# Second attention: query parts in bf16, stacked by transfers within SBUF, and a new order of the phase

### What is the reference?

```python
h = (x - mu) * rsqrt(var + EPS) * ln_w + ln_b
q = h @ w_q
k, v = split(h @ w_kv)
q, k = _rope(q, theta), _rope(k, theta)
qk = einsum('bhkd,bhqd->bhkq', q, k) * HD ** -0.5
t = 1.0 + qk + 0.5 * qk * qk          # Taylor softmax
attn = t / sum(t, axis=-1)
x = _layernorm(x + (attn @ v) @ w_o)
```

### What was edited?

The rotated queries are no longer multiplied in float32. VectorE splits each chunk of QR into three bf16 parts whose sum is QR (`part_q`: cast, subtract, cast, subtract), SyncE copies them with 12 transfers a chunk (32 rows of one part each) from SBUF to SBUF so that the three parts of one quarter of the rows lie in 96 rows, and a form is one bf16 product with 96 rows. The float32 forms used 64 rows of the array, and the forms of the two row halves stood in alternation (`UP`). All five lists of the phase are new; the query work now runs up to two batches ahead. The core of the diff:

```diff
-        self.forms = s.sb("forms", [P, 2, 2, P])
+        self.forms = s.sb("forms", [P, 2, P])
+        self.forms16 = s.sb("forms16", [PARTS * P // 4, 2, P], BF16)
...
-        su.then_wait(nc.gpsimd.tensor_copy(forms[:, 1, :, :], forms[:, 0, :, :]))
+        su.then_wait(nc.gpsimd.tensor_copy(self.forms16[:, :, :], forms[0:PARTS * P // 4, :, :]))
...
+            @block.sync
+            def _(sp):
+                for c in range(CHUNKS):
+                    sp.wait_ge(q_parted, c + 1)
+                    reach(sp, formed, PH * (c - 1))
+                    for q in range(QUARTERS):
+                        reach(sp, stacked[q], 16 * PARTS * c)
+                        for part in range(PARTS):
+                            sp.dma_start(QS[part * ROWS:(part + 1) * ROWS, c % 2, q, :], QP[q * ROWS:(q + 1) * ROWS, c % 2, part, :])\
+                                .then_inc(stacked[q], 16)
...
                     pool.wait_ge(q_spun, m.c + 1)
-                    reach(pool, formed, PH * (m.c - 1))
+                    reach(pool, q_rest, m.c - 1)
...
-                    run(b, (power_in, 0, 2), (add_q, 0, 1), (add_k, 0, 1), (square_k, 0, 1), (add_q, 1, 1), (power_in, 1, 2), (add_k, 1, 1),
-                        (square_k, 1, 1), (power_out, 0, 0), (power_out, 1, 0))
-                for b in range(-1, B):
+                    run(b, (add_q, 1, 1), (add_k, 0, 1), (square_k, 0, 1), (power_out, 1, -1), (power_in, 0, 3),
+                        (add_q, 0, 2), (add_k, 1, 1), (square_k, 1, 1), (power_out, 0, 0), (power_in, 1, 3))
+                for b in range(-2, B + 1):
...
-                    if n == 0:
-                        pe.wait_ge(q_ready, m.c + 1)
+                    quarter, par = n // 2, n % 2
+                    if par == 0:
+                        pe.wait_ge(stacked[quarter], 16 * PARTS * (m.c + 1))
                     reach(pe, ft_ready, PH * m.c + n - 1)
-                    quarter, par = UP[n] // 2, UP[n] % 2
-                    rows = slice(64 * (quarter // 2), 64 * (quarter // 2) + 64)
-                    nc.tensor.matmul(pF[n % 2][:, :], kept.forms[rows, quarter % 2, par, :], QR[rows, m.u, :], start=True, stop=True).then_inc(formed, 1)
+                    nc.tensor.matmul(pF[n % 2][:, :], kept.forms16[:, par, :], QS[:, m.u, quarter, :], start=True, stop=True).then_inc(formed, 1)
...
-                    run(b, (turn_h, 0, 1), (make_q, 0, 1), (make_kv, 0, 1), (turn_h, 1, 1), (read_out, 0, 0, 0), (form, 0, 1, 0),
-                        (turn_out, 0, 0, 0), (read_out, 0, 0, 1), (make_kv, 1, 1), (turn_out, 0, 0, 1), (form, 0, 1, 1), (form, 0, 1, 2),
-                        (make_q, 1, 1), (form, 0, 1, 3), (form, 0, 1, 4), (form, 0, 1, 5), (read_out, 1, 0, 0), (form, 0, 1, 6),
-                        (form, 0, 1, 7), (turn_a, 0, 0), (read_out, 1, 0, 1), (form, 1, 1, 0), (form, 1, 1, 1), (turn_out, 1, 0, 0),
-                        (form, 1, 1, 2), (project, 0, 0), (form, 1, 1, 3), (turn_out, 1, 0, 1), (form, 1, 1, 4), (gather, 0, 1),
-                        (turn_a, 1, 0), (form, 1, 1, 5), (form, 1, 1, 6), (project, 1, 0), (gather, 1, 1), (form, 1, 1, 7),
-                        (turn_z, 0, 1), (mix_z, 0, 1))
-                for b in range(-1, B):
+                    run(b, (make_q, 1, 1), (turn_z, 0, 0), (make_kv, 0, 1), (mix_z, 0, 0), (read_out, 0, 0, 0), (form, 0, 1, 0),
+                        (read_out, 0, 0, 1), (form, 0, 1, 1), (turn_out, 0, 0, 0), (form, 0, 1, 2), (turn_out, 0, 0, 1), (form, 0, 1, 3),
+                        (turn_h, 0, 2), (form, 0, 1, 4), (make_kv, 1, 1), (form, 0, 1, 5), (turn_a, 0, 0), (form, 0, 1, 6),
+                        (project, 0, 0), (form, 0, 1, 7),
+                        (make_q, 0, 2), (gather, 0, 1), (read_out, 1, 0, 0), (form, 1, 1, 0), (read_out, 1, 0, 1), (form, 1, 1, 1),
+                        (turn_out, 1, 0, 0), (form, 1, 1, 2), (turn_out, 1, 0, 1), (form, 1, 1, 3), (turn_h, 1, 2), (form, 1, 1, 4),
+                        (turn_a, 1, 0), (form, 1, 1, 5), (project, 1, 0), (form, 1, 1, 6), (gather, 1, 1), (form, 1, 1, 7))
+                for b in range(-2, B):
...
-                    run(b, (take_h, 0, 1), (take_out, 0, 0, 0), (take_v, 0, 1), (take_h, 1, 1), (take_out, 0, 0, 1), (take_form, 0, 1, 0),
-                        (take_form, 0, 1, 1), (take_form, 0, 1, 2), (take_form, 0, 1, 3), (take_form, 0, 1, 4), (take_form, 0, 1, 5),
-                        (take_out, 1, 0, 0), (take_form, 0, 1, 6), (take_form, 0, 1, 7), (take_a, 0, 0), (take_form, 1, 1, 0),
-                        (take_form, 1, 1, 1), (take_out, 1, 0, 1), (take_form, 1, 1, 2), (take_form, 1, 1, 3), (norm_in, 0, 2),
-                        (take_form, 1, 1, 4), (take_v, 1, 1), (take_a, 1, 0), (norm_in, 1, 2), (take_form, 1, 1, 5),
-                        (take_form, 1, 1, 6), (norm_out, 0, 0), (take_z, 0, 1), (take_form, 1, 1, 7), (take_zt, 0, 1), (norm_out, 1, 0))
-                for b in range(-1, B):
+                    run(b, (take_z, 0, 0), (norm_in, 1, 2), (take_zt, 0, 0), (norm_out, 1, -1), (take_v, 0, 1), (take_out, 0, 0, 0),
+                        (take_form, 0, 1, 0), (take_out, 0, 0, 1), (take_form, 0, 1, 1), (take_form, 0, 1, 2), (take_form, 0, 1, 3),
+                        (take_h, 0, 2), (take_form, 0, 1, 4), (take_form, 0, 1, 5), (take_a, 0, 0), (take_v, 1, 1), (take_form, 0, 1, 6),
+                        (take_form, 0, 1, 7),
+                        (norm_in, 0, 3), (take_out, 1, 0, 0), (take_form, 1, 1, 0), (take_out, 1, 0, 1), (norm_out, 0, 0), (take_form, 1, 1, 1),
+                        (take_form, 1, 1, 2), (take_form, 1, 1, 3), (take_h, 1, 2), (take_form, 1, 1, 4), (take_a, 1, 0),
+                        (take_form, 1, 1, 5), (take_form, 1, 1, 6), (take_form, 1, 1, 7))
+                for b in range(-2, B + 1):
...
+                def part_q(m):
+                    dve.wait_ge(q_ready, m.c + 1)
+                    for q in range(QUARTERS):
+                        reach(dve, stacked[q], 16 * PARTS * (m.c - 1))
+                    parts = QP[:, m.u]
+                    nc.vector.tensor_copy(parts[:, 0, :], QR[:, m.u]).then_inc(q_high, 1)
+                    dve.wait_ge(q_high, m.c + 1)
+                    nc.vector.tensor_tensor(R[:, :], QR[:, m.u], parts[:, 0, :], ALU.subtract).then_inc(q_rest, 1)
+                    dve.wait_ge(q_rest, m.c + 1)
+                    nc.vector.tensor_copy(parts[:, 1, :], R[:, :]).then_inc(q_mid, 1)
+                    dve.wait_ge(q_mid, m.c + 1)
+                    nc.vector.tensor_tensor(parts[:, 2, :], R[:, :], parts[:, 1, :], ALU.subtract).then_inc(q_parted, 1)
...
-                    run(b, (stats_in, 0, 2), (spin_q, 0, 1), (spin_k, 0, 1), (stats_in, 1, 2), (divide, 0, 0, 0), (divide, 0, 0, 1),
-                        (shift_in_by, 0, 2), (spin_q, 1, 1), (spin_k, 1, 1), (divide, 1, 0, 0), (add_x, 0, 0), (shift_in_by, 1, 2),
-                        (divide, 1, 0, 1), (stats_out, 0, 0), (add_x, 1, 0), (shift_out_by, 0, 0), (stats_out, 1, 0),
-                        (shift_out_by, 1, 0), (take_mixed, 0, 1))
-                for b in range(-1, B):
+                    run(b, (spin_q, 1, 1), (stats_out, 1, -1), (spin_k, 0, 1), (take_mixed, 0, 0), (shift_out_by, 1, -1), (part_q, 1, 1),
+                        (stats_in, 0, 3), (divide, 0, 0, 0), (divide, 0, 0, 1), (shift_in_by, 0, 3), (add_x, 0, 0),
+                        (spin_q, 0, 2), (stats_out, 0, 0), (spin_k, 1, 1), (part_q, 0, 2), (shift_out_by, 0, 0), (stats_in, 1, 3),
+                        (divide, 1, 0, 0), (divide, 1, 0, 1), (shift_in_by, 1, 3), (add_x, 1, 0))
+                for b in range(-2, B + 1):
```

More of the change, by code:

```diff
@@ L47 @@
 GB = B // GROUPS
+PARTS = 3
 class Step:
@@ L337, in build_forms @@
         su.done(nc.gpsimd.memset(half[:, :], 0.5))
-        su.done(nc.gpsimd.memset(forms[:, :, :, :], 0.0))
+        su.done(nc.gpsimd.memset(forms[:, :, :], 0.0))
         su.done(nc.gpsimd.memset(source[:, :], 0.0))
@@ L344, in build_forms @@
             e = pick[:, H * par:H * par + H].rearrange("p (r d) -> p r d", r=2)
-            u = forms[:, 0, par, 0:2 * F].rearrange("p (r f) -> p r f", r=2)
+            u = forms[:, par, 0:2 * F].rearrange("p (r f) -> p r f", r=2)
             for r in range(2):
@@ L359, in build_forms @@
         w = source[:, 0:2 * F].rearrange("p (r f) -> p r f", r=2)
-        u = forms[:, 0, 0, 0:2 * F].rearrange("p (r f) -> p r f", r=2)
+        u = forms[:, 0, 0:2 * F].rearrange("p (r f) -> p r f", r=2)
         cut = [pick[:, k:k + 2].rearrange("p (r f) -> p r f", f=1) for k in (16, 18)]
@@ L373, in build_forms @@
         su.then_wait(nc.gpsimd.tensor_tensor(w[:, :, 44:45], w[:, :, 44:45], tmp[:, :, 0:1], ALU.add))
-        for quarter in range(4):
-            rows = slice(32 * quarter, 32 * quarter + 32)
-            su.then_wait(nc.gpsimd.memset(forms[rows, 1 - quarter % 2, :, :], 0.0))
```

(32 more changed lines are left out.)

### Where does the old version spend its time?

The page is one execution under the profiler, slowest core; times in us unless marked ns, Lnnn a source line. Parts: engine busy times, 40 slices in busy tenths (PEclk is TensorE's granted clock), DMA queues, the critical chain, the costliest instruction groups (busy, mean ns, idle before and its releaser), DMA issues. The chain is left out here.

```text
span 1700.8 us, 40999 instructions
## 1 busy us (share of the span) xinstructions
PE 1573.2 (92%) x14986; PEld 805.6 (47%) x14986; DVE 1392.4 (82%) x2956; ACT 1182.9 (70%) x2452; POOL 800.1 (47%) x621
## 2 busy tenths in 40 slices
PE   6699999999999999979999998999999989799897
PEld 4122223222222322245676765667677755444454
DVE  6799999999999999668999996689999968443355
ACT  6188888888888888856788874278887744555421
POOL 3512222222222214339888891388888825654301
PEclk9599999999999999999999999999999999999999
DMA  6104110000000000111223222222242222000001
GB/s 190 53 25 138 35 42 21 21 20 21 20 21 21 22 22 17 50 58 45 60 56 81 62 56 67 73 56 56 57 98 60 52 58 68 1 1 2 1 19 32
DMA packets 125210, 79.10 MB, mean 47 GB/s; under 512 B 51438, under 2 KB 111904, under 8 KB 124758
## 3 DMA queue, kind: packets, MB, share of 16 engines
q1 hardware_dynamic: 122774, 75.24, 16.9%
q10 hardware_dynamic: 1152, 0.71, 0.2%
q0 software_dynamic: 1088, 0.55, 0.1%
HBM read 42.65 MB, written 16.79 MB: 35 GB/s over the span
## 5 line engine op out<-in xcount | busy, mean ns | idle before, releaser
L1263 DVE TENSOR_REDUCE hd_top<-kept_pair 128x1 f32<-128x512 f32 x1024 | 624.0, 682 | 32.5 <-PE kept_pair L1094 32.2
L1231 ACT ACTIVATE hd_E<-kept_pair 128x1024 f32<-128x1024 f32 x512 | 524.5, 1025 | 87.9 <-PE kept_pair L1110 66.5
L1094 PE MATMUL kept_pair<-l_K,l_Q 48*128 48x512 bf16 x1024 | 343.1, 396 | 19.0 <-PEq L474 14.2
L1127 PE MATMUL kept_pair<-hd_E,l_V 128*32 128x256 f32 x4096 | 328.1, 392 | 18.0 <-ACT hd_O L1206 17.8
L1110 PE MATMUL kept_pair<-l_Q,l_K 50*128 50x512 bf16 x1024 | 310.8, 384 | 1.0 <-ACT hd_E L1231 0.9
L1038 POOL TENSOR_TENSOR hd_inv<-hd_OS,hd_minus 128x16 f32<-128x16 f32 x30 | 87.3, 2909 | 424.2 <-ACT hd_OS L1219 411.6
L1995 POOL TENSOR_TENSOR w_inv<-w_ss,w_mhalf 128x16 f32<-128x16 f32 x64 | 186.5, 2913 | 0.0
L1889 ACT ACTIVATE kept_pair<-kept_pair,w_nb 128x128 f32<-128x128 f32 x512 | 178.5, 365 | 6.5 <-DVE w_nb L2081 4.7
L1984 POOL TENSOR_TENSOR w_C<-w_C,w_N 128x1024 f32<-128x1024 f32 x64 | 151.1, 2361 | 57.6 <-DVE w_N L2055 57.5
L1127 PEld LDWEIGHTS kept_pair<-hd_E,l_V 128*32 128x32 f32 x4096 | 81.9, 108 | 171.4 <-issue 124.9
L1110 PEld LDWEIGHTS kept_pair<-l_Q,l_K 50*128 50x128 bf16 x1024 | 59.0, 94 | 194.4 <-issue 183.7
(11 more groups left out here) (272 smaller groups left out, 2826.4 us busy)
## 6 DMA issues: line engine op xcount, KB each, us to landing
w_VA<-w_V SPq DMA_DIRECT2D x127, 128.0 KB, 2.3
l_Q<-q_parts SPq DMA_DIRECT2D x181, 32.0 KB
l_K<-k_parts SPq DMA_DIRECT2D x168, 32.0 KB
m<-early_rows SPq DMA_DIRECT2D x64, 64.0 KB, 1.7
f_H<-m SPq DMA_DIRECT2D x32, 128.0 KB, 2.9
f_X<-m SPq DMA_DIRECT2D x16, 256.0 KB, 2.9
q_parts<-pj_ptq SPq DMA_DIRECT2D x8, 384.0 KB, 3.2
k_parts<-pj_ptk SPq DMA_DIRECT2D x8, 384.0 KB, 2.9
```

The costliest lines, as they stand in the source:

```text
L1094: nc.tensor.matmul(px[:, :], Q[m.j][rows, m.z, b, t * P:(t + 1) * P], K[m.j][rows, b, k * 512:(k + 1) * 512], start=True, stop=True).then_ ...
L1127: last = nc.tensor.matmul(pO[VW * b:VW * b + VW, cols], V[n.j][:, b * NT + g, :], E[g % SLOTS][:, b, cols], start=(g == 0 and half == 0), ...
L1231: nc.scalar.activation(E[g % SLOTS][:, 2 * k:2 * k + 2, :], pS[k][:, :, :], ACT.Exp).then_inc(exped[k], 1)
L1263: nc.vector.tensor_reduce(top2[m.z][:, ROW_ORDER[q], k:k + 1], pX[slot][:, :], AX.X, ALU.max).then_inc(topped, 1)
```

### How fast was the old version?

| | us |
|---|---|
| timed runs, median (lowest to highest) | 1702.63 (1702.61 to 1703.75) |
| span of the profiled execution | 1700.8 |
| first instruction of the second attention on TensorE | 1456.3 |
| read-out of batch 0 / batch 1 / batch 3 begins | 1492.2 / 1528.9 / 1599.9 |
| next phase begins | 1620.1 |
| in the stretch 1492 to 1600 (108.0 us), busy: TensorE / ScalarE / GpSimd / VectorE | 99.76 / 63.30 / 53.14 / 42.37 |

### What happened to the run time?

Slower: a run takes 3.4% more time than it did.

The changed kernel took 1761.41 us (median, 1760.52 to 1765.69) against 1703.19 us before on the same chip: 1.0345 times as long, 95% interval 1.0327 to 1.0364, or 58 us more. The prediction was 1729 us, 1706 to 1744. It had the direction, and less than half of the size.

A forecast was written before the change was run, and what follows sets the result against it. The prediction took the phase as bound by TensorE, but held up by the new lists: +28 us in five waiting halves, -2.5 in the free one, +3 at the ends, rounded down to +26: 1729 us, 1706 to 1744 in 8 of 10.

The forecast's parts named there:

- The main cause: Second attention, batches 0 to 2: VectorE, ScalarE and TensorE wait for GpSimd's late power_out; five halves take 117 us, not 89.
- The first half of a step: Batches 1 and 2: about 14 us to shift_out_by, then some 12 us of read-out, divide, turns and projection: 26 us.
- The second half: Batches 0 to 2: VectorE's shift_out_by waits for the late power_out here too; the half comes to 19 to 23 us.
- The half free of the wait: One half between the fill and the last batch meets no late power_out and saves 2 to 3 us.
- The eight bf16 products of a chunk: TensorE's forms: an estimated 2 to 2.5 us a chunk, where the float32 forms took 6.2 us.
- the saving in busy time: TensorE, all operands in time: a chunk needs about 14 to 15.5 us instead of 17.8, some 3 us less.
- The split: VectorE, during the wait for power_out: three or four operations of up to 0.69 us fit into about 7.5 us.
- Filling: Start of the phase: costs 1 to 2 us more, as split and transfers stand before the first form.
- Draining: End of the phase: costs about 2 us more, as the last two read-outs no longer overlap.
- rounding down: Whole sum: +28 - 2.5 + 3 taken as +26, as GpSimd and TensorE may overlap more than counted.

### Why the prediction had the direction and not the size

**The main cause, right.** The three batches from the first read-out of batch 0 to that of batch 3 took 148.5 us where 107.7 stood. The forecast was that the new lists put GpSimd's power of the output norm behind the squares of the keys, that VectorE's shift, ScalarE's norm and all behind them wait for it in five halves of a step (a half is the work on one chunk), and that this outweighs cheaper forms. It holds. The chain shows in the changed kernel as foreseen: VectorE waits 7.1 us for the power, ScalarE 10.6 us, TensorE 7.5 us. Moving that one operation ahead of the squares, with nothing else changed, brought 1761.4 down to 1737.5 us. Moving the two divides of a chunk (in the second halves with the shift) ahead of VectorE's split as well brought 1716.2 us. So the main cause of the 58 us is the order of the new lists: two moves within them, without a change to the work, gave 45 us back; some 14 us over the kernel before run beside them (1702.5) stayed. It is not the bf16 products: with float32 products, no split and no transfers the same lists took 1796.3 us. (That this is even more than 1761.4 comes in part from the float32 products themselves, 71.6 us of TensorE's time in three batches where they had been 37.1.)

**The first half of a step, right.** 26 us were forecast; the trace has 26.6 and 28.4 us in batches 1 and 2 (1540.7 to 1567.3, 1594.0 to 1622.4).

**The second half, mis-sized: this is the term that failed first.** 19 to 23 us were forecast, and 27.1 and 26.7 us came in batches 0 and 1 (1513.6 to 1540.7, 1567.3 to 1594.0). In batch 2, where no further queries are projected or split, it was 22.1 us (1622.4 to 1644.5). That the half waits was right (TensorE stood 9.2, 8.0 and 6.4 us in front of the second turn_out). Two sizes were not. GpSimd's run of add_k, square_k and power was put at 7.5 us; it took 7.2 us alone (1546.8 to 1554.0) and 8.3 us beside the split (1573.6 to 1581.9). And the rest of the half was put at the durations of the kernel before. Behind the wait of batch 1 four transposes took 1.08 us and a projection 2.07 us, where 0.66 and 1.16 us stood. The granted clock of that half is 0.70.

**The half free of the wait, wrong.** The forecast let it save 2 to 3 us, as a chunk would need 14 to 15.5 us with all operands in time. It took 21.3 us (1492.3 to 1513.6) where a half took 17.8. No power is late there, but divide stands behind the split (and stats_in), and the split runs beside GpSimd's squares: it takes 5.8 us, and TensorE waits 3.8 us. The timeline of the changed kernel:

```profile
1497.79 1.51 DVE L2884 CAST la_QP<-la_QR 128x512 bf16<-128x512 f32 x1
...
1499.10 2.09 POOL L2668 TENSOR_TENSOR la_FK<-la_FK 128x1024 f32<-128x1024 f32 x1
...
1499.33 2.40 DVE L2886 TENSOR_TENSOR la_R<-la_QR,la_QP 128x512 f32<-128x512 f32 x1
...
1501.77 0.78 DVE L2888 CAST la_QP<-la_R 128x512 bf16<-128x512 f32 x1
...
1502.59 1.04 DVE L2890 TENSOR_TENSOR la_QP<-la_R,la_QP 128x512 bf16<-128x512 f32 x1
...
1506.03 1.04 PE L2761 MATMUL kept_pair<-kept_ident,la_OT 128*128 128x128 f32 x4 [3.81 <-DVE la_A L2922]
```

The eight bf16 products of a chunk were also put too low, at 2 to 2.5 us, which no run shows. The kernel before has other bf16 products of 512 columns, at a mean of 0.38 to 0.40 us; the forms took 0.38 us each at the upper level of the clock and 0.61 to 0.63 at the lower, 23.7 us for the 48 of three batches, 4.0 us a chunk. And with the power and the divides both ahead, three batches took 109.8 us, 18.3 us a half. So the saving in busy time was put too high (some 3 us a half, 18 in six halves; TensorE had 13.8 us less to do in that run) and was no saving in time: TensorE was idle for 24.1 us instead of 8.2, most of it in waits for ScalarE. That the short forms hide less of those waits is the likely reason; no run shows it alone.

**The split, mis-sized.** It was taken as at most 2.8 us and hidden in the wait for the power. Where it ran beside GpSimd's squares it took 5.3 to 5.8 us (a cast 2.14 us for 0.43). In the second halves of batches 0 and 1 the wait did hide it (it ended 3.1 us ahead of the power), in the first half of batch 0 it did not. With the power ahead nothing hid it, and TensorE waited 16.3 us for divide in three batches. With the divides ahead of it too the kernel took 21 us less: 12.0 in the batches, 6.3 in the drain, and some 2.5 because the phase began earlier (it began between 1452.4 and 1457.0 us in the five changed kernels, which nothing here explains).

**Filling, mis-sized: 1 to 2 us forecast, 8.2 measured.** The forecast priced the split and the transfers ahead of the first form. Taking both out did not shorten the fill: with float32 forms on the new lists it took 44.6 us against 44.1. But TensorE had 5.7 us more to do in it (35.9 us busy against 30.2), while its waits for transfers (2.8 us) were gone and those for the squares of the keys fell from 3.2 to 0.5 us; so what split and transfers cost in the fill stays open. One wait stands in both: TensorE waited 4.0 us for the second chunk's normed input. ScalarE's list has the norm of the third chunk ahead of that copy, and that norm waits for a power that GpSimd starts only when its memset of 3.51 us and the shorter ones behind it are done. The timeline of the changed kernel:

```profile
1458.82 1.01 POOL L2497 TENSOR_TENSOR kept_rstd<-kept_veps,kept_mhalf 128x4 f32<-128x4 f32 x1
...
1460.12 1.65 ACT L2520 ACTIVATE kept_N<-kept_token_rows,kept_shift,kept_rstd 128x128 f32<-128x128 f32 x4 [6.56 <-DVE kept_shift L2512]
...
1461.67 0.76 ACT L2534 ACTIVATE kept_HT<-kept_pair,kept_bias,kept_gain 128x512 f32<-128x512 f32 x1
...
1462.48 2.08 PE L2699 MATMUL kept_pair<-kept_HT,kept_wqkv 128*128 128x512 f32 x2 [4.03 <-ACT kept_HT L2534]
```

It is the same pattern as the main cause, an early piece of work ahead of an urgent one in a strict list, and the forecast did not have it here. The rest of the fill's loss stands at a clock of 0.76 instead of 0.92; no run takes it apart.

**Draining, mis-sized: 2 us forecast, 10.9 measured.** The same list drained in 25.0 us at a granted clock of 0.93 (power and divides ahead), where 20.4 stood at 0.88. So about 4.6 us go with the read-outs that no longer overlap, and the other 6.3 us with the clock of 0.55.

**In one sum.** The forecast had +25.5 us in the three batches and +3 at the two ends, less 2.5 by rounding down; measured were +40.8 and +19.1, less 2.4 by the earlier start. Of the 40.8 us lost in the three batches, 26.7 went with the power moved ahead, 12.0 more with the divides moved ahead, and 2.1 stayed. Of the loss at the ends 6.3 us of the drain went; 8.6 us of fill and 4.6 us of drain stayed. The step that failed as a whole is that all durations were taken from rows at a clock of 0.97, for a phase whose waits brought it to 0.73.

### What carries over to other kernels?

Where engines work through fixed lists, check a new order by asking of every entry what it waits for and what stands behind it on the same engine. A small late operation (here 1.0 us on an engine that was busy for a third of the time) can hold three engines. Then price the wait with the clock: work behind a wait of several us on TensorE took 1.6 to 1.8 times its former duration here. Cutting TensorE's work did not pay here, as nothing else was ready to fill the time. Keep a side product like the split behind what the critical engine waits for, and look at what GpSimd does while VectorE works on SBUF.

### What did the runs show of the hardware that was not expected?

- In the three batches of the changed kernel TensorE's six longest waits, 3.8 to 9.2 us, were each followed by work at the lower level: after 7.5 us of waiting at 1557.0 a read-out took 1.93 us instead of 1.06. Behind shorter waits both levels occur: with the power ahead, four transposes took 0.63 us after a wait of 2.5 us (1509.6), and a read-out 1.93 us after another of 2.5 us (1551.7). The drain had a granted clock of 0.55 in three kernels and of 0.82 and 0.93, with the same list, in the two whose batches ahead of it had the fewest waits for divide (none and 3.0 us, against 15.6 to 28.5 us). Why the clock went with them no run shows.
- VectorE's operations on SBUF stretched beyond the end of GpSimd's instruction: subtraction 0.69 to 1.64 us, cast 0.43 to 2.14 us. GpSimd's square of 2.03 us took 2.36 us at the same time.
- Two float32 forms of 64 rows, issued one behind the other on different row halves, take hardly more than one. The timeline of the kernel before:

```profile
1539.81 1.12 PE L2701 MATMUL kept_pair<-la_QR,kept_forms 64*128 64x512 f32 x2 [0.77 <-ACT la_FT L2809]
...
1541.86 1.13 PE L2701 MATMUL kept_pair<-la_QR,kept_forms 64*128 64x512 f32 x4
```

  x2 is one form, x4 are two. The lists of before keep such pairs together. The new lists set other work between them, and the float32 forms then cost 56.0 us for 48 of them (power_out ahead, clock 0.94), 1.17 us each, where in the kernel before it was 37.1 us for 48, 0.77 us each. So the runs with float32 forms price the new order with this loss in it.
- The transfers within SBUF cost TensorE no wait in the three batches: 24 of 32 KB in the stretch 1540 to 1600, a median of 1.9 us from issue to landing. TensorE waited 2.8 us for them in the whole phase, all of it while the phase fills.
